# Key projection stage: four PSUM banks in turn, transposes four tiles behind, constant matmuls between the first pieces, half of the first loads issued from ScalarE

**Profiler page.** How to read it: one execution, slowest core, us unless ns; L and a number is a source line. 1 busy time by engine, 2 the same in 40 slices (tenths; PEclk the granted TensorE clock), 3 DMA queues, 4 the chain that set the end, 5 groups by cost and what they waited for, 6 DMA issues and landing times.

```text
span 650.3 us, 11304 instructions
## 1 busy us (share of the span) xinstructions
PE 599.2 (92%) x2898; PEld 278.8 (43%) x2898; DVE 460.5 (71%) x1083; ACT 408.0 (63%) x1115; POOL 261.5 (40%) x203
## 2 busy tenths in 40 slices
PE   3969999999998999998899999999998999995997
PEld 1434544444443444443344444444444444443443
DVE  4896886676666687887788888888886644567333
ACT  4866434655553577788999999999995443532200
POOL 0390013344520255556877777777773000003000
PEclk9999999999999999999999999999999999995999
DMA  7931102444420279886999999898999656410001
GB/s 209 423 118 64 66 1 82 161 162 161 161 70 27 50 173 216 203 187 121 186 180 191 169 170 170 168 170 170 165 175 237 225 192 235 156 61 0 1 2 66
DMA packets 179602, 93.41 MB, mean 144 GB/s; under 512 B 170344, under 2 KB 170472, under 8 KB 175728
## 3 DMA queue, kind: packets, MB, share of 16 engines
q1 hardware_dynamic: 179568, 93.02, 57.0%
HBM read 50.00 MB, written 1.05 MB: 78 GB/s over the span
## 4 chain that ended last, share of the span: by engine, by line
PE 29%; POOL 26%; issue 25%; DVE 11%; ACT 4%; DMA 2%; POOLq 1%; SPq 0%; DVEq 0%; ACTq 0%
PE bank L1309 25%; POOL arena L483 20%; POOL arena L473 5%; PE bank L1622 1%; DMA arena<-in_stream 1%; PE bank L1656 1%; DVE arena L997 1%; DVE arena L963 1%; DVE arena L1005 1%; DMA arena<-in_ffn_scale 1%; DVE arena L819 1%; DVE arena L883 1%; DVE arena L1056 1%; ACT arena L609 1%; ACT arena L527 1%
## 5 line engine op out<-in xcount | busy, mean ns | idle before, releaser
L1309 PE MATMUL bank<-arena 128*128 128x512 f16 (+1 forms) x2448 | 550.4, 381 | 38.3 <-DVE arena L1134 12.6
L1309 PEld LDWEIGHTS bank<-arena 128*128 128x128 f16 (+1 forms) x2448 | 235.6, 98 | 331.9 <-issue 44.2
L483 POOL TENSOR_TENSOR arena<-arena 128x512 f16<-128x512 f32 x128 | 148.3, 1159 | 46.2 <-ACT arena L726 45.3
L731 ACT ACTIVATE arena<-arena,lift 128x512 f32<-128x512 f32 x128 | 91.8, 717 | 14.2 <-DVE lift L1156 10.0
L809 DVE SCALAR_TENSOR_TENSOR arena<-arena 128x512 f16<-128x512 f32 (+1 forms) x104 | 72.3, 749 | 34.6 <-ACT arena L507 34.6
L1153 DVE CUSTOM_DVE_ANT_0 arena<-bank,arena 128x512 f32<-128x512 f32 x128 | 87.6, 684 | 4.8 <-POOL arena L483 4.1
L507 ACT ACTIVATE arena<-arena 128x512 f16<-128x512 f32 (+1 forms) x104 | 57.6, 616 | 39.7 <-PE bank L1309 34.6
L726 ACT ACTIVATE arena<-arena 128x512 f16<-128x512 f32 x128 | 78.5, 614 | 0.0
L473 POOL TENSOR_TENSOR arena<-arena 128x512 f16<-128x512 f32 x32 | 45.1, 1408 | 70.0 <-DVE arena L1075 70.0
L453 POOL TENSOR_TENSOR arena<-arena 128x1024 f32<-128x1024 f32 x11 | 26.0, 2360 | 48.5 <-ACT arena L609 48.4
L527 ACT ACTIVATE bank<-bank 128x128 f32<-128x128 f32 x128 | 33.8, 264 | 17.0 <-PE bank L1309 16.3
(11 more groups left out here) (150 smaller groups left out, 509.6 us busy)
## 6 DMA issues: line engine op xcount, KB each, us to landing
arena<-in_stream SPq DMA_DIRECT2D x28, 1024.0 KB, 4.9
arena<-in_ffn_scale SPq DMA_DIRECT2D x11, 768.0 KB, 4.7
arena<-in_ffn_int SPq DMA_DIRECT2D x11, 512.0 KB, 3.4
arena<-arena SPq DMA_TRANSPOSE x160, 3.3
arena<-in_stream SPq DMA_DIRECT2D x8, 256.0 KB, 6.2
arena<-in_nat SPq DMA_DIRECT2D x2, 1024.0 KB, 9.8
arena<-in_x SPq DMA_DIRECT2D x1, 1024.0 KB, 7.8
out<-arena SPq DMA_DIRECT2D x4, 256.0 KB, 2.2
```

Source lines behind the costliest of these rows:

```text
L483: nc.gpsimd.tensor_tensor(p_nat[u][:, S2:2 * S2], xn[:, (u + 2) % 4, :], p_nat[u][:, 0:S2], ALU.subtract).then_inc(p_lo, 1)
L731: nc.scalar.activation(xn[:, (u + 2) % 4, :], xn[:, (u + 2) % 4, :], ACT.Exp, bias=lift[:, u % 4:u % 4 + 1], scale=-1.0, accum_out=psum_p[ ...
L1309: mm = nc.tensor.matmul(out_ap, w, m, start=start and n == 0, stop=stop and n == 3 * len(pairs) - 1, skip_group_check=True)
```

**Starting point.**

| what | value |
|---|---|
| time, median of 3 runs | 652.04 us (651.95 to 653.46) |
| the profiled execution's own time / span of its profile | 652.14 us / 650.3 us |
| TensorE (PE) busy | 599.2 us, 92% |
| VectorE (DVE) busy | 460.5 us, 71% |
| ScalarE (ACT) busy | 408.0 us, 63% |
| GpSimd (POOL) busy | 261.5 us, 40% |
| granted TensorE clock, mean | 0.983 |
| DMA in the first of 40 slices / in the second | 209 GB/s / 423 GB/s |

**Computes.**

```python
# cross_attention_states: the context, (2, 512, 512); k_proj_w: (1024, 512)
k = (cross_attention_states @ k_proj_w.T).reshape(B, KV, NUM_KV_HEADS, HEAD_DIM).transpose(0, 2, 1, 3)
...
var = jnp.mean(xf * xf, axis=-1, keepdims=True)
k = w * (xf * jax.lax.rsqrt(var + eps)).astype(x.dtype)      # per head of 128
...
q1 = fake_quant(x1, x1_scale, x1_zp)                         # x1: layernorm(x)
q2 = fake_quant(x2, x2_scale, x2_zp)                         # x2: the context
return jnp.matmul(q1, q2)
```

**Change tried.** The key matmuls go in turn through four banks (0, 1, 4, 5) where there were two, and `k_unit` has four slots. Tile n's matmuls wait for `k_unit` of tile n-4, and transpose and cuts of a tile come four tiles behind its matmuls; the two transpose banks stay as they were. ScalarE's squares go to banks 6 and 7, whose values nobody reads. TensorE runs 64 constant matmuls of 128 columns ahead of the first piece and 20 after each of the first three pieces of tile 0. The four loads of the first key-weight item are issued by ScalarE instead of SyncE. Loops of ScalarE and VectorE over the second half are unrolled, and TensorE's order at the end of the stage is changed.

```diff
@@ -46,6 +46,7 @@
 SC_IOTA, SC_BEFORE, SC_PLACE, SC_TILE8, SC_N, SC_N8 = 0, 512, 640, 644, 648, 648 + STEPS
 SC_COLS = SC_N8 + STEPS
 CROSS_BANKS = [6, 7, 2, 3]
+K_BANKS = [0, 1, 4, 5]
 V_BANKS = [[0, 1, 4, 5], [0, 1, 2, 3]]
 TURN_BANKS = {1: [6, 7, 4, 5], 2: [4, 5, 6, 7], 3: [4, 5, 6, 7]}
 
@@ -110,8 +111,7 @@
         wk_lo = at(164, 2 * ITEM, F16).rearrange("p (h n) -> p h n", h=2)
         q2 = at(172, B * KT * D, BF16).rearrange("p (b k n) -> p b k n", b=B, k=KT)
         q1T = at(180, KT * 512, BF16).rearrange("p (k n) -> p k n", k=KT)
-        k_unit = at(184, 2 * 512, F32).rearrange("p (s n) -> p s n", s=2)
-        k_square = at(188, 2 * 512, F32).rearrange("p (s n) -> p s n", s=2)
+        k_unit = at(184, 4 * 512, F32).rearrange("p (s n) -> p s n", s=4)
         q1 = at(192, T * D, BF16).rearrange("p (t n) -> p t n", t=T)
         col_term = at(196, B * D, F32).rearrange("p (b n) -> p b n", b=B)
         cross = at(200, 2 * D, F32).rearrange("p (s n) -> p s n", s=2)
@@ -202,6 +202,7 @@
 
         const_in = sem("const_in")
         eps_set = sem("eps_set")
+        ones_set = sem("ones_set")
         x_loaded = sem("x_loaded")
         start_in = [sem(f"start_in{c}") for c in range(C)]
         nat_loaded = [sem(f"nat_loaded{b}") for b in range(B)]
@@ -341,9 +342,8 @@
 
 
             for c in range(C):
-                for r in range(2):
-                    sp.dma_start(ring[:, r, c * 512:(c + 1) * 512],
-                                 stream[r][:, c * 512:(c + 1) * 512]).then_inc(start_in[c], 16)
+                sp.dma_start(ring[:, 0, c * 512:(c + 1) * 512],
+                             stream[0][:, c * 512:(c + 1) * 512]).then_inc(start_in[c], 16)
             sp.dma_start(small[:], small_in).then_inc(const_in, 16)
             sp.dma_start(shift[:], shift_in).then_inc(const_in, 16)
             sp.dma_start(ident[:], ident_in).then_inc(const_in, 16)
@@ -544,6 +544,9 @@
                                          scale=[1.0, W_SCALE][r]).then_inc(cut_hi, 1)
 
 
+            for c in range(C):
+                nc.scalar.dma_start(ring[:, 1, c * 512:(c + 1) * 512],
+                                    stream[1][:, c * 512:(c + 1) * 512]).then_inc(start_in[c], 16)
             act.wait_ge(eps_set, 1)
             nc.scalar.activation(table[:, 0:1], eps[:], ACT.Sqrt)
             for p in range(C):
@@ -553,12 +556,11 @@
             def k_tail(half, i, par):
                 norm_hi(8 * half + i, par, kT_hi[:, REP * half:REP * half + REP, bass.ds(i * P, P)], cst[:, 11:12])
 
-            def k_step(half, i, par):
-                norm_square(8 * half + i, par, k_square[:, par, :], bank[par])
-                if not (isinstance(i, int) and i < 2):
-                    k_tail(half, i - 2, par)
-                elif half:
-                    k_tail(0, 6 + i, par)
+            def k_step(half, i):
+                n = 8 * half + i
+                norm_square(n, n % 2, bank[6 + n % 2], bank[K_BANKS[n % 4]])
+                if n >= 4:
+                    k_tail((n - 4) // 8, (n - 4) % 8, n % 2)
 
             def v_cut_piece(i):
 
@@ -573,18 +575,14 @@
                     layer_norm_std(0, 0, T)
                 for r, pieces in START_PIECES[i]:
                     cut(r, r % 2, cut_target(r)[0], [1.0, W_SCALE][r % 2], pieces)
-                k_step(0, i, i % 2)
+                k_step(0, i)
             for slot in range(2):
                 act.wait_ge(ring_in[slot], 32)
-            for u in range(2):
-                k_step(1, u, u)
-                v_cut_piece(u)
-            with act.Fori(1, 4) as m:
-                for u in range(2):
-                    k_step(1, 2 * m + u, u)
-                    v_cut_piece(2 * m + u)
-            k_tail(1, 6, 0)
-            k_tail(1, 7, 1)
+            for i in range(8):
+                k_step(1, i)
+                v_cut_piece(i)
+            for i in range(4, 8):
+                k_tail(1, i, i % 2)
 
             act.wait_ge(const_in, 48)
             nc.scalar.activation(gate_hi[:], small[:, 24:56], ACT.Copy, scale=W_SCALE).then_inc(cst_ready, 1)
@@ -833,11 +831,13 @@
                 nc.vector.reciprocal(inv_rms[:, par, :], rms[:, par, :]).then_inc(n_inv, 1)
                 dve.wait_ge(n_inv, n + 1)
                 if unit is k_unit:
-                    wait(dve, n_turned, n - 1)
+                    slot = n % 4
+                    wait(dve, n_turned, n - 3)
                 else:
+                    slot = par
                     wait(dve, q_cut_lo, n - 17)
                 nc.vector.scalar_tensor_tensor(
-                    unit[:, par, :].rearrange("p (h n) -> p h n", h=REP),
+                    unit[:, slot, :].rearrange("p (h n) -> p h n", h=REP),
                     source[:].rearrange("p (h n) -> p h n", h=REP), 1.0 / W_SCALE,
                     inv_rms[:, par, :].unsqueeze(2).broadcast_to([P, REP, HD]), ALU.mult,
                     ALU.mult).then_inc(n_unit, 1)
@@ -850,7 +850,7 @@
 
             nc.vector.memset(eps[:], EPS).then_inc(eps_set, 1)
             nc.vector.memset(eps_q[:], EPS * Q_SCALE).then_inc(eps_set, 1)
-            nc.vector.memset(ones_b[:], 1.0)
+            nc.vector.memset(ones_b[:], 1.0).then_inc(ones_set, 1)
             nc.vector.memset(nmax[:], P_LIFT)
             for p in range(C):
                 for r in range(2):
@@ -864,12 +864,11 @@
                 norm_lo(8 * half + i, par, kT_hi[:, hs, bass.ds(i * P, P)], kT_lo[:, hs, bass.ds(i * P, P)],
                         cst[:, 11:12])
 
-            def k_step(half, i, par):
-                norm_scale(8 * half + i, par, k_unit, bank[par])
-                if not (isinstance(i, int) and i < 2):
-                    k_tail(half, i - 2, par)
-                elif half:
-                    k_tail(0, 6 + i, par)
+            def k_step(half, i):
+                n = 8 * half + i
+                norm_scale(n, n % 2, k_unit, bank[K_BANKS[n % 4]])
+                if n >= 4:
+                    k_tail((n - 4) // 8, (n - 4) % 8, n % 2)
 
             def v_cut_piece(i):
                 piece = bass.ds(i * 512, 512)
@@ -936,22 +935,18 @@
                     cut(r, r % 2, hi, lo, [1.0, W_SCALE][r % 2], pieces)
                 if i >= 5:
                     quantise_tokens(i - 5)
-                k_step(0, i, i % 2)
+                k_step(0, i)
             quantise_tokens(3)
-            for u in range(2):
-                k_step(1, u, u)
-                v_cut_piece(u)
-            with dve.Fori(1, 3) as m:
-                for u in range(2):
-                    k_step(1, 2 * m + u, u)
-                    v_cut_piece(2 * m + u)
-            for i in range(6, 8):
-                k_step(1, i, i % 2)
+            for i in range(8):
+                k_step(1, i)
                 v_cut_piece(i)
-                quantise_context(i - 6)
-            k_tail(1, 6, 0)
+                if i >= 6:
+                    quantise_context(i - 6)
+            k_tail(1, 4, 0)
+            k_tail(1, 5, 1)
             turned_q1(0)
             turned_q1(1)
+            k_tail(1, 6, 0)
             k_tail(1, 7, 1)
             turned_q1(2)
             turned_q1(3)
@@ -1320,12 +1315,12 @@
                                                  ident[:])
                     mm.then_inc(xT_turned, 1)
 
-            def norm_turn(n, par, unit):
+            def norm_turn(n, slot):
                 pe.wait_ge(n_unit, n + 1)
                 wait(pe, n_lo, n - 1)
                 for h in range(REP):
-                    mm = nc.tensor.transpose(bank[2 + par][:, h * HD:(h + 1) * HD],
-                                             unit[:, par, h * HD:(h + 1) * HD], ident[:])
+                    mm = nc.tensor.transpose(bank[2 + slot % 2][:, h * HD:(h + 1) * HD],
+                                             k_unit[:, slot, h * HD:(h + 1) * HD], ident[:])
                 mm.then_inc(n_turned, 1)
 
             def kv_project(i, where, half, w_hi, w_lo):
@@ -1335,36 +1330,43 @@
                                               w_lo[:, half, c * 512:(c + 1) * 512])) for c in range(C)])
 
 
-            def k_step(half, i, par):
+            def warm_up(count):
+                for _ in range(count):
+                    nc.tensor.matmul(bank[7][:, 0:P], ones_b[:], ones_b[:], start=True, stop=True,
+                                     skip_group_check=True)
+
+            def k_step(half, i, u):
                 n = 8 * half + i
-                wait(pe, n_unit, n - 1)
+                wait(pe, n_unit, n - 3)
                 if isinstance(n, int) and n == 0:
 
+                    pe.wait_ge(ones_set, 1)
+                    warm_up(64)
                     for c in range(C):
                         pe.wait_ge(cut_lo, 2 * (c + 1))
                         mm = three(bank[0][:], [((cT_hi[:, c, 0:P], cT_lo[:, c, 0:P]),
                                                  (wk_hi[:, 0, c * 512:(c + 1) * 512],
                                                   wk_lo[:, 0, c * 512:(c + 1) * 512]))],
```

(35 more changed lines are left out.)

**Effect.** About level: a run takes 0.47% less time than it did.

The changed kernel takes 648.88 us (647.98 to 650.19, 6 runs) where the kernel before takes 652.75 us (651.01 to 653.97, 6 runs): a ratio of 0.9953, 95% interval 0.9938 to 0.9968. That is 3.1 us less, 2.1 to 4.0 us by the interval (each bound times 652.75 us). Ratio and interval are an estimate from all runs; the two medians by themselves lie 3.9 us apart, inside that interval.

What follows compares the result with a forecast made beforehand. In the key stage TensorE should set the pace but waits for VectorE. Banks 5, constant matmuls 0.8 and split loads 1.2 sum to 7.0 us saved: 645.0 us predicted, range 641.5 to 649.0.

Steps and rivals of the forecast that it cites:

- the direction: Whole kernel: faster by over 0.3% at chance 0.87, within 0.3% at 0.08, slower by over 0.3% at 0.05.
- Of 5.9 + 1.6 = 7.5 us I count 5: Key stage: four banks let TensorE run two tiles further ahead, saving 5 us of waits for VectorE and slow clock.
- VectorE's jam: Key stage's first half: VectorE busy 15.89 of 16.30 us from 32.5 to 48.8 us; the jam itself stays.
- one wait: Key stage: one wait expected at the transposes, which need the cuts of older tiles, with some slow clock after it.
- The constant matmuls: Kernel start: 30 matmuls take 7.69 us where 6.9 would do; constant matmuls should take 0.8 us of that.
- The split loads: Kernel start: two issuing engines bring the last first piece sooner and move the whole stage; 1.2 us, an estimate.
- what is gained in the stage stays behind it: Behind the key stage: TensorE runs without gaps, so the whole 7.0 us gained stays.
- The way to slower that was named: Start: 64 constant matmuls outlast the first piece, issues delay ScalarE's cuts, jam gives nothing back: 654.5 us; slower, chance 0.05.

**Why the prediction was right on the direction and wrong on the main term.**

**What the gain is.** The kernel is 3.1 us faster (2.1 to 4.0) because its first pieces come sooner and VectorE starts sooner, not because of the four banks. With the early loads and the constant matmuls alone, on two banks, the kernel took 2.7 us less (1.6 to 3.8), and the quantised product, the first TensorE work that needs the whole key stage, started at 75.72 us; it started at 77.60 us before and at 75.49 us with the whole change. With four banks alone it started at 77.69 us. This start is the mark in what follows. In steps of the profiled executions: four banks +0.09 us (77.60 to 77.69), split loads -2.87 us (to 74.82), constant matmuls +0.67 us (to 75.49); together -2.11 us. "Four banks" stands here for all of the change but its start: the banks, the four slots, the squares in two further banks, the unrolled loops and the new order at the end.

Each mark is of one execution. With four banks alone TensorE's first tiles ran slower than before, though their matmuls and banks are the same there (from 14 to 16 us 6 matmuls against 9). So the step of the banks is probably a few tenths too bad and that of the split loads as much too good; on top of the early start the banks brought 0.23 us (75.72 to 75.49). In time the kernel with four banks alone took 1.3 us less (0.4 to 2.2), which its mark does not explain. In the profiled pair a stretch at 207 us, far behind the key stage, was 1.6 us shorter; whether the banks have a part in that stays open.

**The step that failed: "Of 5.9 + 1.6 = 7.5 us I count 5" for the banks.** TensorE's waits for scaled tiles (5.9 us) and the slow clock behind the longest (1.6 us) were to go for the most part, since TensorE could run two tiles further ahead. Alone the banks moved the mark 0.09 us later, on top of the early start 0.23 us earlier. Three things were missed (tiles are counted from 0, so that the ninth is tile 8).

1. VectorE's jam is at its worst just ahead of the ninth tile, where it quantises the fourth token tile, and its two passes there take 4.24 us, held up by GpSimd's passes over the context (0.85 us where GpSimd is idle). Until VectorE is through, TensorE has to wait; the banks only change at which instruction. With the banks alone VectorE got to the ninth tile at 47.43 us instead of 47.67 us.
2. The transposes were forecast to cost "one wait", but they set the lead. TensorE runs in program order, and a tile's transposes wait for the cuts of the tile two before, since there are still two transpose banks. With the banks alone TensorE stood at 49.12 us with tile 10's matmuls done but two tiles' transposes more to do than before, when it stood at 48.72 us. One tile of 2.6 us done ahead, less two transposes of 0.43 us, less 0.40 us of a later end of the wait, leaves 1.3 us, not two tiles of lead.
3. The transposes left over come at the end, where each needs the other engines' cuts of the one two before: a new wait of 1.32 us ahead of tile 14's transposes takes that 1.3 us back. So the wait was moved and split, not removed: 5.9 us before, 4.9 us after, and the slow-clock tile behind the long wait stayed (4.37 us before, 4.09 us after). That one wait would stay at the transposes was foreseen; that it would be as long as before (3.2 us) was not.

With VectorE's block moved from ahead of the ninth tile to behind the twelfth, the changed kernel's quantised product started at 72.23 us and the kernel took 9.0 us less than before (7.4 to 10.7). With the same move, the early start and only two banks it started at 71.03 us, and the kernel took 7.1 us less (5.6 to 8.6). So the order of VectorE's program was the limit in either form. Whether four banks pay once it is lifted is not shown: the times agree within their intervals, and the mark with four banks holds a load that took 7.4 us instead of 4.7 us.

**The constant matmuls: forecast -0.8 us, measured +0.67 us at the same mark.** The part on the matmuls' pace was right: in the trace after, the 51 matmuls from 12.83 us on take 11.18 us, 0.219 us each, against 0.256 us for the 30 before. But with split loads and no constant matmuls it is already 0.234 us (54 in 12.66 us). And the pieces' matmuls no longer wait for data only: the last 20 constant matmuls (1.28 us) still run when the last piece is cut, and VectorE, which sets the pace, gets its first tile later (15.26 us with them, 14.66 us without).

**The split loads: forecast -1.2 us, measured -2.87 us at the mark.** The direction was right, the size too small. Before, SyncE needs 4.26 us to issue the eight loads; after, SyncE and ScalarE need 1.93 and 1.97 us side by side, so the last first load goes out about 2.3 us earlier and VectorE's last first cut ends at 12.25 instead of 14.22 us. That is not all of it: in the step that measured -2.87 us, from four banks alone to split loads without constant matmuls, this cut came 1.8 us earlier (12.17 instead of 13.94 us). The rest, 1.1 us, matches TensorE's faster first tiles (from 14 to 16 us 11 matmuls instead of 6). The prediction had counted a better pace to the constant matmuls alone. TensorE stands less between the first pieces there (0.45 and 0.62 us instead of 2.65 us); that this is the reason is not shown, and part of it is the slow start told above.

The Trainium skill says in "DMA: Bandwidth & Descriptors", section "Issuing engines are not separate DMA queues", that issuing from several engines saves only the issue time of the sequencer, usually small beside the transfer. The trace agrees that issue time is saved; here it is not small, with 2.3 us saved (4.26 - 1.97) and a last first cut 1.8 us earlier.

**Sum and passage.** Forecast -5 - 0.8 - 1.2 = -7.0 us; measured at the mark +0.09 + 0.67 - 2.87 = -2.11 us. The median of 648.88 us lies just inside the stated range (641.5 to 649.0 us); that is luck, since the term that made up most of the forecast did not come. That what is gained in the stage stays behind it was right: the two profiled spans differ by 1.9 us.

**Slower.** The way to slower that was named, constant matmuls past the first piece, is partly there: the 64 of them end at 7.2 us, but the first piece was cut at 6.8 us, so it cost tenths of a microsecond and not 2.

**What to carry to other kernels.**

Before an engine is given more buffers to run ahead, find the instruction of the engine it waits for that comes last, and ask whether the buffers let that instruction come earlier; if it sits behind unrelated work in the same program order, move that work first (here one moved block gave 3.3 us at the mark, four banks a few tenths at most). A deeper pipeline moves work to its end: count what is left over there, and every resource that was not deepened (here two transpose banks). At the start of a kernel the time to issue loads from one engine can decide when the data is there (here 4.26 us for eight loads); warm-up work has to be shorter than the gap it fills.

**What the runs showed of the hardware.**

**A VectorE pass can be held for nearly a whole GpSimd pass.** The same two VectorE passes (128x512, SBUF to SBUF) took 2.07 and 2.17 us beside GpSimd's passes over 128x2048, ending 0.28 us behind each, and 0.42 and 0.43 us without them. It is not so beside every pass: beside GpSimd's passes over 128x512 they took 0.41 to 0.61 and 0.72 to 0.88 us. When they were moved away, another VectorE pass, with two inputs in SBUF, took 2.37 us beside such a GpSimd pass where it takes 0.68 us. The Trainium skill states in "SBUF — State Buffer", section "Who interferes with whom", that VectorE and GpSimd share a pair of ports, that `tensor_scalar` can enter a mode that locks the pair for the whole instruction, and that a VectorE instruction with two SBUF inputs contends with a GpSimd instruction that reads SBUF. The long passes here agree; that it was the ports that held them is not shown by these runs.

**The clock can fall or not at the same place.** After the same wait of 1.51 us at 207 us, in a part of the program that no kernel here changes, six matmuls took 2.71 us in one execution and 1.46 us in another, with granted clocks of 0.93 and 1.00 in the stretch from 190 to 215 us. Such a place is worth 1.6 us, half of what the change brought; a time difference of this size needs the mark in the stage itself beside it.

**The same load can land late.** One 1,024 KB load of the stream took 4.7 us from issue to landing in three profiled kernels and 4.8, 4.8, 6.0 and 7.4 us in the other four. In the last of these ScalarE stood still for 5.96 us until it landed, so a mark of one execution is to be read together with what its engines waited for.
